# Attention scores of two head quads on two 64-row tiles of the array, in a two-layer decoder kernel

## The diff under test

Quads 0 and 1 have their heads in partitions 0 to 63, quads 2 and 3 in 64 to 127. A score matmul now reads only its half of the rows (depth 64) and is placed on the tile of the array with these rows. The keys are written 8 times, not 16: each copy holds one head of the upper and one of the lower half. The steps take the quads in the order 0, 2, 1, 3, and two scores are issued together, every second step. The scores have four banks; the fourth (bank 3) was one of two for values, reciprocals and output projection, which now share bank 2, the last two of them without a second buffer. GpSimd writes the keys of a sequence in one call; at the start of the chain `s1` VectorE writes the first sequence's, in two calls of four copies, and GpSimd writes none of them.

```diff
-NS, NP, NT = 3, 4, 2
+NS, NP, NT = 4, 4, 2
+QUAD_OF = (0, 2, 1, 3)
...
-        S = [ps[:, i, :] for i in (4, 5, 0)]
+        S = [ps[:, i, :] for i in (4, 5, 0, 3)]
...
-        O = [ps[:, 2, :], ps[:, 3, :]]
-        O_PV, O_R, O_PROJ = ([o[:, i * 128:(i + 1) * 128] for o in O] for i in (0, 1, 3))
+        O = [ps[:, 2, i * 128:(i + 1) * 128] for i in range(4)]
+        O_PV, O_R, O_PROJ = O[0:2], O[2], O[3]
...
-            shape, heads = [128, HEADS // parts, keys], slice(part * HEADS // parts, (part + 1) * HEADS // parts)
+            shape, heads = [128, 2 * HQ // parts, keys], slice(part * 2 * HQ // parts, (part + 1) * 2 * HQ // parts)
...
                 def scores(k):
-                    i, q = divmod(k, QUADS)
+                    i, r = divmod(k, QUADS)
...
-                    if k < QUADS // 2 and a == "s1":
-                        pe.wait_ge(at[a, "km0"], g * (QUADS // 2) + k + 1)
-                    elif q % 2 == 0:
-                        pe.wait_ge(at[a, "km"], km_count(chain, g, i, q // 2))
+                    if i == 0 and a == "s1":
+                        pe.wait_ge(at[a, "km0"], g * PAIR + r // PAIR + 1)
+                    elif r == 0:
+                        pe.wait_ge(at[a, "km"], km_count(chain, g, i))
+                    top, masked = 64 * (QUAD_OF[r] // 2), slice(r // PAIR * HQ, (r // PAIR + 1) * HQ)
...
-                    nc.tensor.matmul(S[k % NS][:, 0:HQ * keys], q_T[:, s * LEN:(s + 1) * LEN],
-                                     k_exp[s % 2][:, q * HQ:(q + 1) * HQ, 0:keys],
-                                     start=True, stop=True).then_inc(at[a, "s"], 1)
+                    nc.tensor.matmul(S[k % NS][:, 0:HQ * keys], q_T[top:top + 64, s * LEN:(s + 1) * LEN],
+                                     k_exp[s % 2][top:top + 64, masked, 0:keys], start=True, stop=True,
+                                     tile_position=(top, 0)).then_inc(at[a, "s"], 1)
...
                     if i >= 2:
-                        after_seq(pe, chain, g, "r", i - 2)
+                        after_seq(pe, chain, g, "oT", i - 2)
...
                     after_seq(pe, chain, g, "oT", i)
-                    nc.tensor.matmul(O_PROJ[i % 2], o_T[i % 2][:, :], W(f"{a}_wo"),
+                    if i >= 1:
+                        after_seq(pe, chain, g, "r", i - 1)
+                    nc.tensor.matmul(O_PROJ, o_T[i % 2][:, :], W(f"{a}_wo"),
...
-                for k in range(NS - 1):
+                for k in range(PAIR):
                     scores(k)
...
-                    if k + NS - 1 < steps:
-                        scores(k + NS - 1)
+                    if k % PAIR == 0 and k + PAIR < steps:
+                        for ahead in range(PAIR):
+                            scores(k + PAIR + ahead)
                     if k < steps:
                         transposes(k)
...
-                    for half in range(int(i == 0 and a == "s1"), 2):
-                        nc.gpsimd.tensor_tensor(*masked_k(s, half, 2, ATTN[a]["keys"]), ALU.mult).then_inc(at[a, "km"], 1)
+                    nc.gpsimd.tensor_tensor(*masked_k(s, 0, 1, ATTN[a]["keys"]), ALU.mult).then_inc(at[a, "km"], 1)
...
-        ident=np.eye(128, dtype=np.float32), head_mask=(p[:, None] // DK == np.arange(HEADS)).astype(np.float32),
+        ident=np.eye(128, dtype=np.float32), head_mask=(p[:, None] // DK % (2 * HQ) == np.arange(2 * HQ)).astype(np.float32),
```

More of the change, by code:

```diff
@@ L50 @@
     ffn_w1=(128, FFN_TILES * 128), ffn_b1=(128, FFN_TILES), ffn_w2=(128, FFN_TILES * 128), ffn_b2=(1, DM))
-CONST_W = dict(ident=(128, 128), head_mask=(128, HEADS), rank=(128, EXPERTS), ones=(128, 128))
+CONST_W = dict(ident=(128, 128), head_mask=(128, 2 * HQ), rank=(128, EXPERTS), ones=(128, 128))
 def columns(blob):
@@ L142, in build @@
         k_T = sb("k_T", [128, SG, LEN])
-        k_exp = [sb(f"k_exp{i}", [128, HEADS, LEN]) for i in range(2)]
+        k_exp = [sb(f"k_exp{i}", [128, 2 * HQ, LEN]) for i in range(2)]
         v_pad = sb("v_pad", [128, SG, QUADS, HQ * (HQ * DK + DK)])
@@ L237, in build @@
         for a in ATTN:
-            for n in ("qkv", "q", "k", "v", "km0", "km", "s", "m", "e", "t", "pt", "o", "rt", "rp", "rT", "oT", "op", "r", "st", "mv"):
+            for n in ("qkv", "q", "k", "v", "km", "s", "m", "e", "t", "pt", "o", "rt", "rp", "rT", "oT", "op", "r", "st", "mv"):
                 at[a, n] = sem(f"{a}_{n}")
+        at["s1", "km0"] = sem("s1_km0")
         at["x0", "xb"], at["s1", "xb"] = sem("x0_xb"), sem("s1_xb")
@@ L287, in to_project, with km_count @@
             return i + SG if i is not None and i + SG < SG * len(chain) else None
-        def km_count(chain, g, i, half):
-            first = int(i < SG and chain[0] != "x0")
-            return g * (2 * SG - first) + 2 * (i % SG) + half + 1 - first
+        def km_count(chain, g, i):
+            first = int(i < SG and chain[0] == "s1")
+            return g * (SG - first) + i % SG + 1 - first
         def pair_count(g, p):
@@ L507, in scores @@
                 def scores(k):
-                    i, q = divmod(k, QUADS)
+                    i, r = divmod(k, QUADS)
                     a, s = chain[i // SG], i % SG
                     keys = ATTN[a]["keys"]
-                    if q == 0:
+                    if r == 0:
                         after_seq(pe, chain, g, "q", i)
-                    if k < QUADS // 2 and a == "s1":
-                        pe.wait_ge(at[a, "km0"], g * (QUADS // 2) + k + 1)
-                    elif q % 2 == 0:
-                        pe.wait_ge(at[a, "km"], km_count(chain, g, i, q // 2))
+                    if i == 0 and a == "s1":
[3 more added lines that the diff above has]
+                    top, masked = 64 * (QUAD_OF[r] // 2), slice(r // PAIR * HQ, (r // PAIR + 1) * HQ)
                     if k >= NS:
                         after_step(pe, chain, g, "e", k - NS)
-                    elif k >= 1 and following is not None and chain != ["x0"]:
+                    elif 1 <= k <= HALVES and following is not None and chain != ["x0"]:
                         pe.wait_ge(m_abs, following * 2 + k)
-                    nc.tensor.matmul(S[k % NS][:, 0:HQ * keys], q_T[:, s * LEN:(s + 1) * LEN],
-                                     k_exp[s % 2][:, q * HQ:(q + 1) * HQ, 0:keys],
-                                     start=True, stop=True).then_inc(at[a, "s"], 1)
+                    nc.tensor.matmul(S[k % NS][:, 0:HQ * keys], q_T[top:top + 64, s * LEN:(s + 1) * LEN],
+                                     k_exp[s % 2][top:top + 64, masked, 0:keys], start=True, stop=True,
+                                     tile_position=(top, 0)).then_inc(at[a, "s"], 1)
                 def transposes(k):
@@ L545, in values @@
                             mm = nc.tensor.matmul(O_PV[i % 2][32 * q:32 * q + 32, :], v_head[0:keys, s, q, h_, :],
-                                                  prob_T[q][0:keys, h_, :], start=(h_ == 0), stop=(h_ == HQ - 1),
+                                                  prob_T[QUAD_OF.index(q)][0:keys, h_, :], start=(h_ == 0), stop=(h_ == HQ - 1),
                                                   tile_position=(0, 32 * q))
@@ L551, in transpose_r @@
                     after_seq(pe, chain, g, "rt", i)
-                    nc.tensor.transpose(O_R[i % 2], r_tok[i % 2][:, :, :].rearrange("p h d -> p (h d)"),
+                    if i >= 1:
+                        after_seq(pe, chain, g, "rT", i - 1)
+                    nc.tensor.transpose(O_R, r_tok[i % 2][:, :, :].rearrange("p h d -> p (h d)"),
                                         ident).then_inc(at[chain[i // SG], "rp"], 1)
@@ L802, in exps @@
                 def exps(k):
-                    a, (i, q) = chain[k // STEPS], divmod(k, QUADS)
+                    a, (i, q) = chain[k // STEPS], (k // QUADS, QUAD_OF[k % QUADS])
                     keys = ATTN[a]["keys"]
@@ L816, in copy_r @@
                     after_seq(act, chain, g, "rp", i)
-                    nc.scalar.copy(r_T[i % 2][:, :], O_R[i % 2]).then_inc(at[chain[i // SG], "rT"], 1)
+                    nc.scalar.copy(r_T[i % 2][:, :], O_R).then_inc(at[chain[i // SG], "rT"], 1)
                 def seed(i):
@@ L1091, in mask_first @@
                     after_seq(dve, chain, g, "k", 0)
-                    for quarter in range(QUADS // 2):
-                        nc.vector.tensor_tensor(*masked_k(0, quarter, QUADS, ATTN["s1"]["keys"]), ALU.mult).then_inc(at["s1", "km0"], 1)
+                    for half in range(2):
+                        nc.vector.tensor_tensor(*masked_k(0, half, 2, ATTN["s1"]["keys"]), ALU.mult).then_inc(at["s1", "km0"], 1)
                 def maxima(k):
@@ L1145, in residual @@
                     src = x_biased[a] if ATTN[a]["bias"] else xs[l]
-                    nc.vector.scalar_tensor_tensor(res[:, s, :], src[:, s, :], twice, O_PROJ[i % 2],
+                    nc.vector.scalar_tensor_tensor(res[:, s, :], src[:, s, :], twice, O_PROJ,
```

(12 more changed lines are left out.)

## What the kernel has to compute

```python
qh = (q @ Wq + bq).reshape(B, LQ, 16, 8).transpose(0, 2, 1, 3)
kh = (k @ Wk + bk).reshape(B, LKV, 16, 8).transpose(0, 2, 1, 3)
vh = (v @ Wv + bv).reshape(B, LKV, 16, 8).transpose(0, 2, 1, 3)
scores = jnp.einsum('bhqd,bhkd->bhqk', qh, kh) * scale
attn = jax.nn.softmax(scores, axis=-1)
out = jnp.einsum('bhqk,bhkd->bhqd', attn, vh)
return out.transpose(0, 2, 1, 3).reshape(B, LQ, 128) @ Wo + bo
```

## Where the time went without the edit

| what | before |
|---|---|
| device time, median of 3 | 898.24 us |
| profiled execution: time, span | 899.63 us, 897.5 us |
| mean granted clock of TensorE | 0.961 |
| busy: TensorE matmul, VectorE, ScalarE, GpSimd | 770.2, 721.4, 517.8, 381.4 us |
| in the chain that ended last: TensorE, VectorE, ScalarE | 43%, 33%, 9% |
| in that chain: the scores' matmul (L521) | 11% |

### Profiler output for the unedited kernel

How to read it: one execution, slowest core, us unless ns; L and a number is a source line. 1 busy time by engine, 2 the same in 40 slices (tenths; PEclk the granted TensorE clock), 3 DMA queues, 4 the chain that set the end, 5 groups by cost and what they waited for, 6 DMA issues and landing times.

```text
span 897.5 us, 14784 instructions
## 1 busy us (share of the span) xinstructions
PE 770.2 (86%) x4390; PEld 418.4 (47%) x4390; DVE 721.4 (80%) x1714; ACT 517.8 (58%) x2196; POOL 381.4 (42%) x279
## 2 busy tenths in 40 slices
PE   5657999999878799999877799999977879799975
PEld 2223555466423365556523355646632336455642
DVE  0799785799899876689999977679999978568872
ACT  2543575698543195499743256579854328339851
POOL 2277513543175441264166551454327544246400
PEclk9699999999999999999999899999999999899995
DMA  5221000001022100000112100000102100000000
GB/s 223 69 73 59 13 1 1 3 1 54 12 71 59 35 1 2 2 2 1 54 51 77 36 13 1 1 2 1 54 21 74 48 12 2 1 0 2 1 2 12
DMA packets 12155, 25.82 MB, mean 29 GB/s; under 512 B 1520, under 2 KB 1904, under 8 KB 11952
## 3 DMA queue, kind: packets, MB, share of 16 engines
q1 hardware_dynamic: 12080, 24.91, 8.7%
HBM read 23.73 MB, written 1.18 MB: 28 GB/s over the span
## 4 chain that ended last, share of the span: by engine, by line
PE 43%; DVE 33%; ACT 9%; issue 9%; POOL 4%; DVEq 1%; POOLq 0%; ACTq 0%
PE ps L521 11%; DVE h L1025 10%; PE ps L532 6%; DVE d_bx L1017 6%; ACT prob L810 5%; PE ps L545 5%; PE ps L616 4%; POOL hc L1285 4%; PE ps L359 3%; PE ps L642 2%; DVE prob_T L1107 2%; DVE n_max L1099 2%; PE ps L443 2%; DVE res L1231 2%; PE ps L433 1%
## 5 line engine op out<-in xcount | busy, mean ns | idle before, releaser
L810 ACT ACTIVATE prob<-ps,n_max 128x120 f32<-128x120 f32 (+1 forms) x768 | 268.9, 390 | 11.0 <-DVE n_max L1099 11.0
L1300 POOL TENSOR_TENSOR k_exp<-k_T,const_w 128x960 f32<-128x960 f32 (+1 forms) x92 | 167.0, 1838 | 170.5 <-ACT k_T L762 67.8
L1285 POOL TENSOR_TENSOR hc<-h,c_s 128x512 f32<-128x512 f32 x124 | 157.1, 1269 | 165.6 <-DVE h L1025 165.6
L521 PE MATMUL ps<-k_exp,q_T 128*128 128x480 f32 (+1 forms) x384 | 192.0, 585 | 0.7 <-DVE k_exp L1093 0.6
L810 ACT ACTIVATION_READ_ACCUMULATOR prob<-ps,n_max 128x1 f32 x768 | 179.7, 234 | 0.0
L746 ACT ACTIVATE ps<-dt,neg_a 128x508 f32<-128x508 f32 x128 | 87.7, 687 | 133.6 <-DVE h L1025 132.9
L1099 DVE TENSOR_REDUCE n_max<-ps 128x4 f32<-128x480 f32 (+1 forms) x192 | 127.6, 665 | 39.5 <-PE ps L521 36.9
L1025 DVE TENSOR_TENSOR_SCAN h<-ps,d_bx 128x512 f32<-128x512 f32 x128 | 154.1, 1211 | 0.0
L532 PEld LDWEIGHTS ps<-const_w,prob 128*120 128x120 f32 (+1 forms) x768 | 87.6, 138 | 119.4 <-ACT prob L810 82.9
L1107 DVE COPY prob_T<-ps 120x512 f32<-120x512 f32 (+1 forms) x192 | 130.6, 680 | 11.7 <-PE ps L532 7.8
L443 PE MATMUL ps<-hc,const_w 128*128 128x512 f32 x248 | 128.7, 644 | 12.9 <-POOL hc L1285 12.9
(11 more groups left out here) (148 smaller groups left out, 993.1 us busy)
## 6 DMA issues: line engine op xcount, KB each, us to landing
c_s<-c_rows SPq DMA_DIRECT2D x64, 256.0 KB, 3.2
rest_w<-rest_w_dram SPq DMA_DIRECT2D x1, 2761.0 KB, 11.4
x_pad<-x_pad_dram SPq DMA_DIRECT2D x4, 262.0 KB, 3.2
x<-x_tok_dram SPq DMA_DIRECT2D x4, 256.0 KB, 2.7
out_dram<-x SPq DMA_DIRECT2D x4, 256.0 KB, 2.0
mamba_w<-mamba_w_dram SPq DMA_DIRECT2D x1, 818.0 KB, 4.5
u<-conv_rep_dram SPq DMA_DIRECT2D x1, 512.0 KB, 5.3
ctx_T<-ctx_T_dram SPq DMA_DIRECT2D x4, 120.0 KB, 2.6
```

Source lines behind the costliest of these rows:

```text
L521: nc.tensor.matmul(S[k % NS][:, 0:HQ * keys], q_T[:, s * LEN:(s + 1) * LEN], k_exp[s % 2][:, q * HQ:(q + 1) * HQ, 0:keys], start=True, sto ...
L810: ex = nc.scalar.activation(prob[k % NP][:, h_, 0:keys], S[k % NS][:, h_ * keys:(h_ + 1) * keys], ACT.Exp, bias=n_max[k % NP][:, h_:h_ + 1 ...
L1285: nc.gpsimd.tensor_tensor(hc[i % (2 * NM)][:, :], h[n % NM][:, j, :], c_s[n % NCS][:, :], ALU.mult).then_inc(m_hc, 1)
L1300: nc.gpsimd.tensor_tensor(*masked_k(s, half, 2, ATTN[a]["keys"]), ALU.mult).then_inc(at[a, "km"], 1)
```

## Forecast, written ahead of the run

The prediction took TensorE to hold the attention chains' path narrowly, with VectorE and ScalarE as next floors. Per group 4 x 0.6 + 8 x 0.35 = 5.2 us, times four 21 us, gave 877 us, range 864 to 893.

## On the chip

The kernel now needs 1.2% more time.

The change made the kernel slower: 911.12 us (median of 4 runs, 910.3 to 911.97) beside 898.16 us in the same comparison, a ratio of 1.0125 with the 95% interval 1.0096 to 1.0155. The forecast was 877 us, between 864 and 893.

The account below looks back on a forecast made before the run.

Parts of the forecast that it names:

- A pair costs little more than one score: Attention chains' score matmuls: a pair costs 1.11 us instead of 1.62, saving 1.0 us of TensorE's time a sequence.
- The strongest opposite case: Attention scores: a pair takes 1.8 us, 0.36 us a sequence more, ending near 915 us; slower by over 0.5% given 0.06.
- TensorE holds the path, and what it saves is gained down to the next engine's busy share: Attention chains: TensorE narrowly holds the path; VectorE or ScalarE is the next floor; 5.2 us saved per group, 21 in all.
- 0.6 us a sequence: Cross attention of layer 0: with ScalarE's 83% as next floor, 0.6 of the 1.0 us saved is gained.
- the floor itself: Double chain: VectorE's share limits a sequence to 7.3 to 7.5 us from 7.79; 0.35 us gain taken.
- GpSimd's halved masking is off the path: Key masking, one call of eight blocks instead of two: off the path, chain starts no longer; no gain counted.

## Afterwards

### Why the prediction was wrong

The main cause, in short: cheaper scores were worth about 8 us and not 21, because the time that TensorE saved became waits for the exponentials; issuing the scores in pairs used up that gain; and with the waits TensorE's clock was at half for 126.6 us, not 73.0, which made a loss of it.

**A pair costs little more than one score: right.** The forecast was 1.11 us for a pair (0.81 us and two entries of 0.15 us). The trace after shows 0.97 and 1.01 us in the chain and 1.08 us of busy time, and with the tile alone taken out 1.81 us: 1.8 times faster. The strongest opposite case that was named, a pair that takes 1.8 us because the two instructions of one score hold back the other tile's, did not come; that its 915 us lies near the 911.12 us measured is chance. The Trainium skill, page "TensorEngine Tiling (Array Packing)", section Theoretical Speedup, gives up to 2x for a contraction of 64 or less. This trace agrees, with 1.8x.

**TensorE holds the path, and what it saves is gained down to the next engine's busy share: wrong, and this is the main step that failed.** TensorE was busy for 31.2 of 32 us, and it was read as the pace, with VectorE (93 to 96%) and ScalarE (83 to 91%) as floors above which 21 us were to be had. But most of its scores filled time in which it would have waited. With each score matmul cut to half its columns in the kernel before, order and everything else kept, its scores fell from 192.0 to 113.9 us, the same as by the tiles, and the kernel became only 0.85% faster (ratio 0.9915, 0.9882 to 0.9948; 10 to 12 us at an equal granted clock). The largest error was in `x0`, where 0.6 us a sequence, 9.6 us in all, were taken because ScalarE was busy for only 83%: the stage fell from 151.4 to 150.1 us, TensorE waited, and ScalarE was no busier. The pace there is a ring through engines in program order: ScalarE's exponentials, TensorE's transposes, values and reciprocals, ScalarE's and VectorE's scaling, output projection, next projections, exponentials again. Engines that wait for each other in turn leave no room that can be read from the share of one. In the double chain the floor itself was nearly right: forecast 7.3 to 7.5 us, measured 7.53 us for a middle sequence with VectorE at 17.57 of 18 us, so 0.26 us gained where 0.35 was taken. The whole stage gave 5.0 us where 11.2 were forecast.

**The order of issue was taken as free: wrong, and this uses up the small gain.** The two scores of a pair are issued together so that their tiles can run side by side (no run issues them apart on tiles). So one goes early, and both stand ahead of the transposes of the even steps, where the path runs: right behind the output projection and the projections in one step, right ahead of the transposes, values and reciprocals in the next. In each of these places there was one score of 0.81 us; there is now a pair of 0.97 to 1.01 us. The 0.81 us saved are those of the odd steps, where TensorE now waits: 43.6 us ahead of the transposes' matmuls, not 10.8. The order alone was measured on full-depth scores, where TensorE's work is the same in both: issued in pairs 922.45 us, one per step 899.86 us, a cost of 22.6 us. The tiles gave back 11.3 us of it (911.12 us). In the middle of the double chain, at the full clock, a sequence took 7.79 us before, 7.53 with the cheap scores in their old places, and 7.73 with the pairs on tiles: 0.2 of the 0.26 us went to the order. In the same runs ScalarE's wait for the transposed reciprocals was 27.5 us before, 27.8 with one full-depth score per step, 52.0 with full-depth pairs and 38.7 us with the change; the time of the last three was up by 0, 2.5 and 1.25%.

**The clock was left out of the sum, and here the loss stands.** With the waits TensorE's granted clock fell: the mean went from 0.961 to 0.932, which is 126.6 us at 1.2 GHz instead of 73.0 us. In the second group, where chain `x0` ran wholly at the full clock before and after, it took 38.2 and 38.6 us. In the last group it took 36.7 us before, with 1.1 us at the half clock, and 40.5 us after, with 15.1 us. The first 18 us of chain `x0` of the last group, which starts 6 us later after the change, read as follows, before and then after (window, its length, busy us and instructions of TensorE's matmuls and weight loads, VectorE, ScalarE and GpSimd, then the mean granted clock):

```profile
737.00:755.00 18.00, 17.59 (x132) 10.55 (x134) 13.13 (x31) 16.18 (x90) 10.61 (x6) 1.00 0.00 1
```

```profile
743.00:761.00 18.00, 14.97 (x99) 8.79 (x98) 10.96 (x24) 14.39 (x79) 5.37 (x3) 0.81 0.00 1
```

TensorE was busy for 14.97 us of it at a mean clock of 0.81, not for 17.59 us at 1.00, and 79 instructions of ScalarE were run where there were 90. One matmul of 256 columns in every second step, put into the wait for the exponentials, brought the clock up to 0.955 and the time from 911.12 to 904.38 us. So about 7 of the 13 us lost hang on the clock. That figure is a net one: the same fill in the kernel with half-price scores cost 4.6 us, although the clock there rose too (from 0.940 to 0.957 up to 0.961 to 0.964). The Mamba blocks' 2.6 us are not among the 7. Their code is unchanged, and the half clock in them rose from 20.5 to 30.7 us, but it stayed at 30.7 us, and the blocks at 224.6 us, with the waits filled; and it was 30.7 us, and the blocks took 224.9 us, with one full-depth score per step as well. So neither the pair nor the waits explain them.

**GpSimd's halved masking is off the path: right.** With masks, banks and the shared bank of the change, and full-depth scores issued one per step, the kernel took 899.86 us, a ratio of 1.0000. GpSimd was 86 us less busy, and nothing of that showed in the time.

The Trainium skill, page "TensorEngine Tiling (Array Packing)", section PSUM Bottleneck, warns that tiling speeds up TensorE and not the emptying of PSUM. This trace agrees in part: VectorE's maxima and copies stayed at 126.6 and 131.3 us (127.6 and 130.6 before). VectorE was nearly full only in the middle of the double chain (17.55 of 18 us). In `x0` it had 24.49 of 32 us, and over the run ScalarE waited 38.7 us for TensorE's transposed reciprocals.

What is not settled: how the 5 us that remain with the waits filled divide between the fill's own cost, the 7.1 us at the half clock that `x0` still had, the pair's extra 0.16 to 0.2 us on the path and the waits at the ends of the chains. The stage sums of the filled run put 4.8 us in `x0` (156.2 us against 151.4) and 2.0 us in the Mamba blocks, while `s1`/`x1` was at 270.2 us, slightly under the 271.6 of before. Why the Mamba blocks had more of the half clock is open too.

### What to carry to other kernels

An engine that is 97% busy may hold the pace by very little: make its work cheaper in place, by leaving part of it out, before building the real change. Here computing only half of the scores' columns showed a ceiling of about 8 us with one variant. And when a faster form needs two pieces of work side by side in one engine's program, price both places: the piece that is moved forward delays what stands behind it, and the gap that it leaves may only become a wait.

### What was not expected of the hardware

More work on TensorE made the kernel faster: 88 fp32 matmuls of 256 columns, issued while it waited, brought 6.7 us (911.12 to 904.38 us), because the granted clock rose from 0.932 to 0.955. In the kernel with cheap scores TensorE was busy for even less time (711.3 us, 742.8 with the change), and yet its clock was 0.940 to 0.957 in ten runs, above the 0.932 to 0.935 of the change. So the busy time as a whole does not tell what the clock will do; which waits lowered it was not isolated here.

The clock also differs between executions of one kernel, and the time follows it: the kernel before took 897.34 us at 0.962 and 906.5 us at 0.950. A difference of under 1% between two kernels is best read at an equal granted clock.
